# A second VectorE-made split unit in each cross layer, and PSUM copies of one operand of the field products, in a 512-sample CIN tower

**Profiler page.** How to read it: one execution, slowest core, us unless ns; L and a number is a source line. 1 busy time by engine, 2 the same in 40 slices (tenths; PEclk the granted TensorE clock), 3 DMA queues, 4 the chain that set the end, 5 groups by cost and what they waited for, 6 DMA issues and landing times.

```text
span 509.2 us, 4725 instructions
## 1 busy us (share of the span) xinstructions
PE 476.2 (94%) x1488; PEld 278.6 (55%) x1488; DVE 442.5 (87%) x384; ACT 329.5 (65%) x454; POOL 397.4 (78%) x248
## 2 busy tenths in 40 slices
PE   0079999999999999999999999999999999999997
PEld 0025665645556565656556565656566665656763
DVE  2259999998999999999999999999999999988730
ACT  2246859497585859587585859486675859587622
POOL 6738888879888888979888888979798888647360
PEclk9999999999999999999999999999999999999999
DMA  6679572909256371918265481907364462902000
GB/s 219 160 156 259 146 170 65 225 13 232 51 147 143 104 189 39 242 21 230 54 167 125 114 179 54 232 18 212 72 194 96 137 154 66 224 0 84 0 0 1
DMA packets 24379, 63.56 MB, mean 125 GB/s; under 512 B 6497, under 2 KB 11841, under 8 KB 20258
## 3 DMA queue, kind: packets, MB, share of 16 engines
q1 hardware_dynamic: 20258, 62.20, 47.4%
q0 software_dynamic: 4096, 1.06, 2.1%
HBM read 61.66 MB, written 1.57 MB: 124 GB/s over the span
## 4 chain that ended last, share of the span: by engine, by line
PE 85%; DVE 5%; ACT 3%; issue 3%; DMA 2%; POOL 1%; SPq 0%; DVEq 0%; ACTq 0%
PE y L570 39%; PE y L560 11%; PE y L547 11%; PE y L549 11%; PE y L532 10%; DVE z_plain L408 2%; POOL gathered L324 1%; DMA rot<-x_rows 1%; DVE z_whole L408 1%; DVE z_plain L399 1%; PE h1a L640 1%; ACT h0a L652 1%; PE h1b L640 1%; PE y L538 1%; ACT z_high L655 1%
## 5 line engine op out<-in xcount | busy, mean ns | idle before, releaser
L342 POOL TENSOR_TENSOR z_low<-z_whole,z_high 128x1024 fp32r<-128x1024 f32 x97 | 229.3, 2396 | 38.4 <-ACT z_high L655 38.2
L570 PE MATMUL y<-z_plain,w_plain 128*128 128x512 f32 x512 | 235.4, 592 | 3.0 <-DVE z_plain L408 3.0
L324 POOL DMA_INDIRECT gathered<-table,idx x128 | 123.3, 964 | 34.7 <-issue 32.8
L570 PEld LDWEIGHTS y<-z_plain,w_plain 128*128 128x128 f32 x512 | 96.6, 189 | 91.6 <-issue 84.0
L655 ACT ACTIVATE z_high<-z_whole 128x1024 fp32r<-128x1024 f32 x97 | 100.9, 1054 | 48.8 <-DVE z_whole L408 47.2
L547 PE MATMUL y<-z_high,w_high 128*128 128x512 f32 x256 | 123.5, 482 | 0.6 <-ACT z_high L655 0.3
L549 PE MATMUL y<-z_high,w_low 128*128 128x512 f32 x256 | 100.4, 392 | 0.0
L560 PE MATMUL y<-z_low,w_high 128*128 128x512 f32 x256 | 87.6, 444 | 0.0
L532 PE MATMUL y<-z_plain,w_sb 128*128 128x512 f32 x128 | 59.0, 604 | 26.3 <-DVE z_plain L399 26.3
L655 ACT ACTIVATE rest_parts<-rest_whole 32x512 fp32r<-32x512 f32 x48 | 30.2, 629 | 72.9 <-DVE rest_whole L389 72.1
L547 PEld LDWEIGHTS y<-z_high,w_high 128*128 128x128 f32 x256 | 48.1, 188 | 29.4 <-ACT z_high L655 13.9
(11 more groups left out here) (80 smaller groups left out, 440.9 us busy)
## 6 DMA issues: line engine op xcount, KB each, us to landing
xrep<-x_rows SPq DMA_DIRECT2D x128, 256.0 KB, 9.3
rot<-x_rows SPq DMA_DIRECT2D x32, 512.0 KB, 6.2
rot<-x_rows SPq DMA_DIRECT2D x16, 256.0 KB, 3.1
gathered<-table,idx POOLq DMA_INDIRECT x128, 4.7
rest_rot<-x_rows SPq DMA_DIRECT2D x16, 128.0 KB, 2.1
z_whole<-w SPq DMA_DIRECT2D x2, 512.0 KB, 5.5
w_plain<-w SPq DMA_DIRECT2D x2, 512.0 KB, 6.3
x_rows<-gathered SPq DMA_DIRECT2D x16, 64.0 KB, 1.5
```

The lines of the kernel that those rows point to most:

```text
L324: nc.gpsimd.indirect_dma_start(out=gathered[:, u, q * EMB:(q + 1) * EMB], out_offset=None, in_=table, in_offset=bass.IndirectOffsetOnAxis( ...
L342: nc.gpsimd.tensor_tensor(out=z_low[:, no % SPLIT_RING, :, 0:n], in0=z_whole[:, whole_no[layer, c, k] % WHOLE_RING, :, 0:n], in1=z_high[:, ...
L570: last = nc.tensor.matmul(y_of(layer, c)[:, 0:cols[c]], w_plain[layer][:, j, t, :], z_plain[:, no % PLAIN_RING, t, 0:cols[c]], start=k + t ...
```

**Old kernel.**

- time, median of 3 runs (lowest to highest): 511.4 us (510.0 to 512.08)
- profiled execution: time, span: 511.02 us, 509.2 us
- PE busy: 476.2 us (94%)
- DVE busy: 442.5 us (87%)
- POOL busy: 397.4 us (78%)
- ACT busy: 329.5 us (65%)
- chain that ended last: PE 85%; DVE 5%; ACT 3%; issue 3%; DMA 2%

**Computes.**

```python
e = jnp.stack([tbl_0[ids[:, 0]], ..., tbl_31[ids[:, 31]]], axis=1)   # (512, 32, 16)
x0 = h = e
for i in range(3):                                                  # W0 (128, 1024), W1, W2 (128, 2048)
    z = (x0[:, :, None, :] * h[:, None, :, :]).reshape(B, F * G, E)
    y = relu(einsum('oc,bce->boe', W[i], z) + b[i][None, :, None])
    if i < 2: x_keep, h = y[:, :64, :], y[:, 64:, :]
    else:     x_keep = y
    xs.append(x_keep)
z = sum(concatenate(xs, axis=1), axis=2)                            # (512, 256)
h = concatenate([z, dense_ctx], axis=1)                             # (512, 272)
h = maximum(h @ W_top1 + b_top1, 0)                                 # 512 wide
h = maximum(h @ W_top2 + b_top2, 0)                                 # 256 wide
score = h @ W_top3                                                  # (512, 1)
```

**Change tried.** Unit 3 of each cross layer becomes kind D, units 4 and 5 kind S, and unit 6 stays D: five split units (two D) and three plain ones, where there were four split (one D) and four plain. The ring of high and low parts grows from 5 to 6 units. For every chunk but the first, ScalarE copies the base operand of the rest product and of the field pairs into PSUM banks of `h[1]` that are idle then, and VectorE reads it from there. The `rest_rot` load no longer waits for the field pairs of the chunk before. ScalarE's evacuation of layer 0 is cut in two: the `h` part comes behind the split unit before the last of layer 2, the `kept` part behind the last. The last chunk's D units become S in layer 2, as before.

```diff
--- before.py
+++ after.py
@@ -33,7 +33,7 @@
 
 
 
-KINDS = "PPSSPSDP"
+KINDS = "PPSDSSDP"
 SPLIT_UNITS = [k for k in range(UNITS) if KINDS[k] != "P"]
 PLAIN_UNITS = [k for k in range(UNITS) if KINDS[k] == "P"]
 SPLITS = len(SPLIT_UNITS)
@@ -42,7 +42,7 @@
 PLAIN_RING = 4
 WHOLE_RING = 3
 PSUM_RING = 1
-SPLIT_RING = 5
+SPLIT_RING = 6
 LAG = 2
 LOW_LAG = 3
 XREP_PARTS = 2
@@ -175,6 +175,11 @@
         y = [ps("y0", COLS), ps("y1", COLS)]
         h = [[ps(f"h{layer}{turn}", COLS) for turn in "ab"] for layer in range(2)]
         z_psum = ps("z_psum", PSUM_RING * UNIT * COLS)[:].rearrange("p (r u n) -> p r u n", r=PSUM_RING, u=UNIT)
+
+
+
+        rest_base = h[1][0][0:FIELDS, :]
+        pair_base = h[1][1][:]
         mlp = [z_psum[:, t // UNIT, t % UNIT, :] for t in range(PSUM_RING * UNIT)] + [h[0][t][:] for t in range(TURNS)]
 
         def rows_of(tile, row, count, n):
@@ -220,6 +225,7 @@
         h_ready = [[sem(f"h{layer}{turn}_ready") for turn in "ab"] for layer in range(2)]
         kept_ready = [sem("kept0_ready"), sem("kept1_ready"), sem("kept2_ready")]
         h1_copied = sem("h1_copied")
+        base_ready = sem("base_ready")
         kept01_summed = sem("kept01_summed")
         kept2_summed = sem("kept2_summed")
         dense_cleared = sem("dense_cleared")
@@ -262,7 +268,6 @@
                 sp.wait_ge(x0_stored[c % 2], 32 * (c // 2 + 1))
                 if c:
                     sp.wait_ge(rest_made, c)
-                    sp.wait_ge(plain_made, plain_no[0, c - 1, UNITS0 - 1] + 1)
                 at = x0_dram[c]
                 n = cols[c]
 
@@ -271,6 +276,8 @@
                                    ap=[[n * step, count] for step, count in dims] + [[1, n]])
 
                 sp.dma_start(rest_rot[:, :, 0:n], window(0, (1, FIELDS), (FIELDS // 2, 2))).then_inc(rest_loaded, 16)
+                if c:
+                    sp.wait_ge(plain_made, plain_no[0, c - 1, UNITS0 - 1] + 1)
                 sp.dma_start(rows_of(rot[:], 0, 1, n), window(0, (1, FIELDS), (0, QUARTER))).then_inc(rot_loaded[0], 16)
                 for k in range(UNITS0):
                     sp.dma_start(rows_of(rot[:], 1 + UNIT * k, UNIT, n),
@@ -386,8 +393,11 @@
                     dve.wait_ge(rest_low, c)
                     dve.wait_ge(rest_high, 3 * c)
                 n = cols[c]
+                if c:
+                    dve.wait_ge(base_ready, 2 * c)
                 nc.vector.tensor_tensor(out=rest_whole[:, 0:n], in0=rest_rot[:, 1, 0:n],
-                                        in1=rest_rot[:, 0, 0:n], op=ALU.mult).then_inc(rest_made, 1)
+                                        in1=rest_base[:, 0:n] if c else rest_rot[:, 0, 0:n],
+                                        op=ALU.mult).then_inc(rest_made, 1)
 
             def make_layer0(c):
                 n = cols[c]
@@ -399,7 +409,8 @@
                     nc.vector.tensor_tensor(
                         out=z_plain[:, no % PLAIN_RING, :, 0:n],
                         in0=rows_of(rot[:], 1 + UNIT * k, UNIT, n).rearrange("p (t n) -> p t n", t=UNIT),
-                        in1=rows_of(rot[:], 0, 1, n).unsqueeze(1).to_broadcast([P, UNIT, n]),
+                        in1=(pair_base[:, 0:n] if c else rows_of(rot[:], 0, 1, n)
+                             ).unsqueeze(1).to_broadcast([P, UNIT, n]),
                         op=ALU.mult).then_inc(plain_made, 1)
 
             def multiply(layer, c, k, to):
@@ -508,11 +519,11 @@
                 if c:
                     sum_kept01(c - 1)
                     sum_kept2(c - 1)
-                if c == 3:
-                    make_dense_low()
                 if c + 1 == chunks:
                     make_sums_low(first_sample[c])
                 make_layer(2, c)
+                if c == 3:
+                    make_dense_low()
             sum_kept01(chunks - 1)
             sum_kept2(chunks - 1)
             dve.wait_ge(score_acc, 1)
@@ -675,17 +686,35 @@
                     round_high(rest_parts[FIELDS * part:FIELDS * (part + 1), 0:cols[c]],
                                rest_whole[:, 0:cols[c]]).then_inc(rest_high, 1)
 
-            def evacuate(layer, c):
+            def copy_bases(c):
+                n = cols[c]
+                if c >= 2:
+                    act.wait_ge(plain_made, plains_to[2, c - 2])
+                    act.wait_ge(split_made, splits_to[2, c - 2])
+                act.wait_ge(rest_loaded, 16 * (c + 1))
+                nc.scalar.activation(rest_base[:, 0:n], rest_rot[:, 0, 0:n], ACT.Copy).then_inc(base_ready, 1)
+                act.wait_ge(rot_loaded[0], 32 * (c + 1))
+                nc.scalar.activation(pair_base[:, 0:n], rows_of(rot[:], 0, 1, n), ACT.Copy).then_inc(base_ready, 1)
+
+            def evacuate_h(layer, c):
                 n = cols[c]
                 acc = y_of(layer, c)
                 if layer == 0:
                     act.wait_ge(rest_used, c + 1)
                 else:
                     act.wait_ge(split_used, splits_to[1, c])
+                    if c + 1 < chunks:
+                        act.wait_ge(rest_made, c + 2)
                 up = slice(HALF, P)
                 bias = bias_sb[up, layer:layer + 1]
                 for at in (0, HALF):
                     relu(h[layer][0][at:at + HALF, 0:n], acc[up, 0:n], bias).then_inc(h_ready[layer][0], 1)
+
+            def evacuate_kept(layer, c):
+                n = cols[c]
+                acc = y_of(layer, c)
+                up = slice(HALF, P)
+                bias = bias_sb[up, layer:layer + 1]
                 if layer == 0:
 
                     if c >= 2:
@@ -703,6 +732,8 @@
                     flat = kept01[:, c % 2, 0:n]
                 else:
                     act.wait_ge(h1_copied, c + 1)
+                    if c + 1 < chunks:
+                        act.wait_ge(plain_made, plain_no[0, c + 1, UNITS0 - 1] + 1)
                     flat = h1_flat[:, 0:n]
                 for g in range(QUARTER):
                     at = HALF + SPREAD * ((g + 1) % TURNS)
@@ -740,27 +771,35 @@
                                w_whole[layer][:, j, :, :]).then_inc(w_high_ready, 1)
             act.wait_ge(bias_loaded, 16)
             make_rest_high(0, (0, 1, 2))
-            evacuate(0, 0)
+            evacuate_h(0, 0)
+            evacuate_kept(0, 0)
             for c in range(chunks):
                 turn_h(0, c)
+                if 0 < c < chunks - 1:
+                    copy_bases(c + 1)
                 for j, k in enumerate(SPLIT_UNITS):
                     make_high(1, c, k)
                     if j == 1 and c:
                         evacuate2(c - 1)
                     if j == 2 and c + 1 == chunks:
                         make_top1_high()
+                if c == 2:
+                    make_dense_high()
+                if c == 0:
+                    copy_bases(1)
                 if c + 1 < chunks:
                     make_rest_high(c + 1, (0, 1, 2))
                 else:
                     make_sums_high(c)
-                evacuate(1, c)
-                if c == 2:
-                    make_dense_high()
+                evacuate_h(1, c)
+                evacuate_kept(1, c)
                 turn_h(1, c)
                 for j, k in enumerate(SPLIT_UNITS):
                     make_high(2, c, k)
-                    if j == 1 and c + 1 < chunks:
-                        evacuate(0, c + 1)
+                    if j == SPLITS - 2 and c + 1 < chunks:
+                        evacuate_h(0, c + 1)
+                if c + 1 < chunks:
+                    evacuate_kept(0, c + 1)
             evacuate2(chunks - 1)
             act.wait_ge(top_loaded, 16 * 5)
             for t in range(tiles1):
```

**After the run.** New time over old: 1.0058, so slower.

The changed kernel took 515.14 us (median of 8 runs, 512.97 to 515.96) against 511.74 us (median of 8 runs, 510.0 to 514.74): a ratio of 1.0058, 95% interval 1.0036 to 1.008. It became slower by about 0.6%. The ratios here are estimated from all runs of both kernels, so they differ a little from the quotient of the medians.

The account below looks back on a forecast made before the run. The prediction took TensorE to bound the kernel, VectorE following closely; 4 us over 15 chunks and perhaps 0.5 us in the last chunk made 511.4 + 4.5, about 516 us, range 504 to 520.

Parts of the forecast that it names:

- TensorE's saving comes back in layer 2: Layer 2 of each chunk: ends about 0.6 us later while layer 1 takes 0.34 us less, 0.25 us more per chunk.
- a wait of 0.9 us: TensorE at unit 6 of layer 2: there by 259.7, but must wait for the rounding until about 260.6.
- the new low part on VectorE ahead of unit 6: VectorE, layer 2: unit 6 begins near 258.2 instead of 256.99, and its rounding ends at 260.5.
- a conflict of two SBUF operands with GpSimd: VectorE's rest product: 3.04 us from SBUF operands beside GpSimd, falling to about 0.7 us with one in PSUM.
- this gain pays for VectorE's two added low parts: VectorE, each chunk: the shorter rest product pays for two added low parts of 1.13 us.
- The sum for the repeated chunks: Layers 1 and 2 together: 0.25 us more per chunk, 4 us over 15 chunks.
- The low part that GpSimd gains in the last chunk: Last chunk: GpSimd makes five lows instead of four, perhaps 0.5 us more.

**Why the prediction was right, and which step of it missed.**

The measured outcome is 515.14 us against 511.74 us before, a ratio of 1.0058. A cross layer is made in eight units, numbered 0 to 7; a split unit is worked as a high part, which ScalarE rounds, and a low part, the difference. The main cause of the outcome: splitting a fifth unit shortens TensorE's work by 0.40 us in each cross layer, but in layer 2 TensorE then arrives early at unit 6 and its weight loads idle about 1.0 us for ScalarE's rounding of it, so layer 2 gets 0.51 us longer, 12.92 instead of 12.41 us, and a chunk takes 28.60 instead of 28.48 us. With VectorE's added low part ahead of that unit reduced from 512 columns to 2 and ScalarE's evacuation of layer 0 moved behind the rounding, that wait went, a chunk took 27.71 us and the kernel 503.3 us. The split unit alone, without the PSUM copies, took 515.25 us, as the whole change did. In the profiled executions the longer chunks are 1.27 us of the slowdown and the last chunk 0.45 us; the rest of the 3.4 us between the medians is not tied to the change by any experiment. The wait is why nothing was gained, and only part of why the kernel got slower.

- The prediction said that TensorE's saving comes back in layer 2, because unit 6's rounding would hold it at about the old time while one more pair of low products stands behind. That was right. It put layer 1 at 0.34 us less and layer 2 at 0.6 us more; they were 0.40 less and 0.51 more. It forecast a wait of 0.9 us; the weight loads idled 1.02 us, and the period fell by 0.89 us when the wait was removed.
- It gave one reason for the time of that rounding: the new low part on VectorE ahead of unit 6. That step was incomplete. ScalarE's evacuation of layer 0 into h0, which the change moved to just ahead of the same rounding, ends 0.05 us after VectorE's product of unit 6. With VectorE's low part of unit 3 nearly gone the time was 515.75 us, with the evacuation moved behind the rounding 514.71 us; only both together gave 503.32 us. Removing only the one that the prediction named gained nothing.
- It said that the 3.04 us of VectorE's 32x512 product for layer 0 (the rest product) is a conflict of two SBUF operands with GpSimd, and that one operand in PSUM brings it to 0.7 us. It measured 0.67 us in the changed kernel. The Trainium skill, page "SBUF — State Buffer", section "SBUF: two separate sides", describes a port pair that VectorE with two SBUF inputs and a GpSimd instruction reading SBUF hold exclusively: whichever starts first has it for its whole instruction, and the other is blocked. The traces agree that the product is blocked: it ended 0.55 us after the end of GpSimd's low parts both in the kernel before and with the split unit alone. They don't agree that the block ends with one instruction: in the kernel before the product took 3.2 us or more in 13 of 15 chunks, where one low part takes 2.4 us, and at 242.82 us it started before the last of three low parts (243.28 us) and still ended after it; what was measured decides here.
- It said that this gain pays for VectorE's two added low parts. That step missed: nothing needed paying. The PSUM copies without the fifth split unit took 510.85 us, not told apart from the kernel before, and VectorE's waits for h1 grew from 11.6 to 47.2 us. With the split unit and no copies the rest product fell by itself to a mean of 1.36 us, since it started closer to the end of GpSimd's work, and the time did not change. I repeated this error before I ran the split unit without the copies, where I expected 529 us, by charging the full 3.04 us, most of which is waiting that shrinks when VectorE comes later.
- The sum for the repeated chunks was too high: 0.25 us for each of 15 chunks, about 4 us, against 0.12 us in nearly all, and 1.27 us in all, as the period in which VectorE makes the low parts of the dense inputs got 0.7 us shorter (30.58 to 29.85 us; the change moved them behind layer 2). The low part that GpSimd gains in the last chunk was put at 0.5 us and cost 0.45 us.
- That the total still came close, 516 us against 515.14 us, is in part luck. Two terms that were not in the prediction filled the sum up in the profiled execution. The first is 0.55 us at the first chunks, which is no more than executions of the same code differ by there. The second is 1.7 us in the top layers, where TensorE's granted clock stood at 0.50, its lower level of 1.2 GHz, from about 500.2 to 503.6 us. The work there is the same in both kernels, and the profiled execution of the kernel before shows full clock there. TensorE's stretch ahead of the drop has short 32-column matmuls and a wait of 0.69 us for VectorE's sums; the kernel before has the same stretch with the same wait, at full clock, so these alone don't set the drop off. Removing TensorE's waits for GpSimd in the last chunk did not remove the drop either. The clock was full again from about 503.6 us on, after TensorE had been 83 to 100% busy in each microsecond of the drop. The Trainium skill, page "TensorE: Matmul & The Clock Gate", section "Part 1: The HAM clock gate", says that activity releases the throttled clock; the return agrees with it. What made the clock fall these rows don't show.

How much of the measured 3.4 us is this clock is only partly settled. All 8 runs of the changed kernel had a mean granted clock below 1, and so had 17 of the 32 runs of the kernel before that were taken beside the experiments. Among the runs whose mean clock was 0.997, the changed kernel averaged 514.3 us (5 runs) and the kernel before 511.9 us (11 runs): 2.4 us without a difference in mean clock. The changed kernel with two of the last chunk's GpSimd low parts reduced to 2 columns had a mean clock of 1.0 in two runs, 513.12 and 513.49 us, where the kernel before averaged 510.4 us at that clock (8 runs beside it): 2.9 us. So 1 us of 3.4 or less may be the clock. The profiled executions of all six kernels with five split units show the drop in the top layers and those of the two kernels with four don't, but the runs don't separate them: the PSUM copies without the fifth split unit had a mean clock below 1 in 9 of 10 runs and took 510.85 us. Why the clock falls in some executions stays open.

**What to carry to other kernels.**

When work is taken from the engine that bounds a pipeline, look for the next operand it will reach early, and follow that operand back through every engine that touches it; two supports may end together, and then removing either alone shows nothing, so test them together as well as one by one. An instruction that is long because it stands behind another engine has no fixed length: give its own engine more work ahead of it and it shrinks by itself, so what it costs must be read from its end beside the other engine's end, and not from its mean. Making an engine faster ahead of a place where it waits anyway only lengthens the wait: VectorE's waits for h1 grew from 11.6 to 47.2 us and the time stayed.

**What I had not expected of the hardware.**

A VectorE multiply of 32x512 with two SBUF operands took 3.04 us on average in one order of work and 1.36 us in another, with identical operands; with one operand in PSUM it took 0.67 us. With two SBUF operands it stood, in most chunks of the kernel before, not only through the GpSimd instruction in which it started but through the next one too. GpSimd gained as well: its subtraction for the rest product took 1.27 us in the changed kernel and mostly 2.67 us where VectorE read both operands of its products for layer 0 from SBUF. The granted clock of TensorE halved for about 3.4 us near the end of an otherwise fully clocked execution, with TensorE 83 to 100% busy in each microsecond of the drop, and this differed between executions of one kernel: mean clocks of the kernel before lay between 0.99 and 1.0. Three of the eight profiled executions, all with a mean clock of 0.99, had a second drop to 0.50 between 32 and 42 us.
